# Half of the probability transposes by DMA, 4-byte weighing in two column groups, and scores two tiles ahead in a two-layer graph network kernel

## The edit

- **Tiles 0 to 3 of a unit** are no longer transposed on PE. ACT copies `probs` to a 2-byte high part `d_hi`, POOL subtracts it to get the low part `d_lo` (`low_part`), and SP issues one DMA transpose for each, `d_hi` to `pt_hi` and `d_lo` to `pt_lo`: eight for a unit, 128 x 1024 elements each. `pt_hi` and `pt_lo` hold one half, not two. The factor that `hi` and `lo` applied goes into the exponent through a small DVE addition (`shift`).
- **Tiles 4 to 7** are transposed on PE into banks 4 and 5 alone. DVE copies them out as they are, in 4 bytes (`copy`), in place of `hi` and `lo`.
- **Weighing half 1** takes `pt` in 4 bytes: 8 products with 64 output rows, even ones to partitions 0 to 63 and odd ones to 64 to 127. Their features `xs`, high plus low part, are summed on POOL.
- **Scores** go to banks 0 and 1 or 2 and 3 in turn, and PE issues those of tile `t+2`.
- **`make_h`** writes node half 0 to partitions 0 to 63 and half 1 to 64 to 127 of one bank, 64 output rows each.
- All heads' weights are loaded once (`w_heads`), and POOL copies a head's to `w2` (`next_weights`).
- In L0 a few semaphores are merged.

The diff, cut to its core:

```diff
-        probs = sb("probs", [P, 2, N])
-        pt_hi = sb("pt_hi", [P, 2, T, HALF], FP16)
-        pt_lo = sb("pt_lo", [P, 2, T, HALF], FP16)
+        probs = sb("probs", [P, 4, N])
+        pt_hi = sb("pt_hi", [P, T, HALF], FP16)
+        pt_lo = sb("pt_lo", [P, T, HALF], FP16)
+        pt = sb("pt", [P, T, HALF])
...
         neg_max = sb("neg_max", [P, 2])
+        shift = sb("shift", [P, 2])
+        d_hi = sb("d_hi", [P, 4, N], FP16)
+        d_lo = sb("d_lo", [P, 4, N], FP16)
...
             for half in range(2):
-                sp.dma_start(w2[half * F:half * F + F, :], a["Wh"][0]).then_inc(s("w2_in"), 16)
-            with sp.Fori(1, B * HEADS) as head:
-                sp.wait_ge(s("projected"), 2 * head + 1)
-                for half in range(2):
-                    sp.dma_start(w2[half * F:half * F + F, :], a["Wh"][bass.ds(head % HEADS, 1)].rearrange("a f d -> (a f) d")).then_inc(s("w2_in"), 16)
+                sp.dma_start(w_heads[half * F:half * F + F], a["Wh"].rearrange("h f d -> f h d")).then_inc(s("w2_in"), 16)
+
+            def turn(v, t):
+
+                where = (slice(None), slice(None), slice(t * P, t * P + P))
+                if t == 0:
+                    sp.wait_ge(s("pv"), 8 * v + 4)
+                    sp.nop(nofuse=True)
+                sp.wait_ge(s("d_hi"), 4 * v + t + 1)
+                sp.nop(nofuse=True)
+                sp.dma_start_transpose(pt_hi[where], d_hi[:, t, :]).then_inc(s("turned"), 16)
+                sp.wait_ge(s("d_lo"), 4 * v + t + 1)
+                sp.nop(nofuse=True)
+                sp.dma_start_transpose(pt_lo[where], d_lo[:, t, :]).then_inc(s("turned"), 16)
+
+            with sp.Fori(0, B * HEADS + B) as v:
+                for t in range(BY_DMA):
+                    turn(v, t)
...
             def exp(v, t):
 
-                act.wait_ge(s("masked"), 8 * v + t + 2)
+                if t < BY_DMA:
+                    act.wait_ge(s("shift"), 4 * v + t + 1)
+                    if started(v):
+                        act.wait_ge(s("pT"), 4 * v + t - 3)
+                else:
+                    act.wait_ge(s("masked"), 8 * v + t + 2)
+                    act.wait_ge(s("d_lo"), 4 * v + t - 3)
                 if t % 4 == 0:
                     act.wait_ge(s("rinv"), 2 * v + t // 4 + 1)
-                act.wait_ge(s("pT"), 8 * v + t + 1)
-                act.activation(probs[:, t % 2, :], masked[:, t % 2, :], ACT.Exp, scale=-1.0, bias=neg_max[:, t % 2:t % 2 + 1],
+                act.nop(nofuse=True)
+                act.activation(probs[:, t % 4, :], masked[:, t % 2, :], ACT.Exp, scale=-1.0, bias=(shift if t < BY_DMA else neg_max)[:, t % 2:t % 2 + 1],
                                accum_out=sums[:, t:t + 1]).then_inc(s("probs"), 1)
...
             def hi(v, t):
 
-                if t % 4 == 0:
-                    act.wait_ge(s("pv"), 4 * (2 * v + t // 4) + 4)
-                act.wait_ge(s("pT"), 8 * v + t + 3)
-                act.activation(pt_hi[:, t // 4, :, t % 4 * P:t % 4 * P + P],
-                               ps[:, 2 + 2 * (t % 2):4 + 2 * (t % 2), :].rearrange("p a (m n) -> p (a m) n", n=P), ACT.Copy, scale=PSC).then_inc(s("hi"), 1)
+                act.wait_ge(s("probs"), 8 * v + t + 3)
+                if t == 0 and started(v):
+                    act.wait_ge(s("turned"), 128 * v)
+                act.nop(nofuse=True)
+                act.activation(d_hi[:, t, :], probs[:, t, :], ACT.Copy).then_inc(s("d_hi"), 1)
...
             def scores(v, t, out_unit):
 
-                pe.wait_ge(s("masked"), 8 * v + t + 1)
+                if started(v) or t > 0:
+                    pe.wait_ge(s("masked"), 8 * v + t)
                 if t % 4 == 0:
                     pe.wait_ge(s("y_out"), 2 * v + t // 4 + 1)
                 for part, y in enumerate((y_hi, y_lo)):
                     for c in range(2):
-                        last = nc.tensor.matmul(ps[:, c, :], at(y, v % 2, slice(t * P, t * P + P)),
+                        last = nc.tensor.matmul(ps[:, 2 * (t % 2) + c, :], at(y, v % 2, slice(t * P, t * P + P)),
                                                 at(ax, batch_of(v, out_unit), slice(c * HALF, c * HALF + HALF)),
                                                 start=(part == 0), stop=(part == 1), skip_group_check=True)
                 last.then_inc(s("scores"), 1)
 
-            def transpose(v, t):
+            def turn(v, t):
+
                 pe.wait_ge(s("probs"), 8 * v + t + 3)
-                pe.wait_ge(s("lo"), 8 * v + t + 1)
+                if started(v) or t > BY_DMA:
+                    pe.wait_ge(s("copied"), 4 * v + t - BY_DMA)
                 for m in range(T):
-                    last = nc.tensor.transpose(ps[:, 2 + 2 * (t % 2) + m // 4, m % 4 * P:m % 4 * P + P], probs[:, t % 2, m * P:m * P + P], ident[:])
+                    last = nc.tensor.transpose(ps[:, 4 + m // 4, m % 4 * P:m % 4 * P + P], probs[:, t % 4, m * P:m * P + P], ident[:])
                 last.then_inc(s("pT"), 1)
 
             def weigh(v, cc, part, out_unit):
 
                 if part == 0:
-                    pe.wait_ge(s("hi"), 4 * (2 * v + cc) + 4)
                     pe.wait_ge(s("osum"), 2 * v + cc + 1)
-                for m in (2 * part, 2 * part + 1):
-                    nc.tensor.matmul(ps[:, 6, :], at(x2, batch_of(v, out_unit), m, slice(0, P)), pt_hi[:, cc, m, :], start=(m == 0), stop=False)
-                if part == 0:
-                    pe.wait_ge(s("lo"), 4 * (2 * v + cc) + 6)
-                for m in (2 * part, 2 * part + 1):
-                    last = nc.tensor.matmul(ps[:, 6, :], at(x2, batch_of(v, out_unit), m, slice(0, P)), pt_lo[:, cc, m, :], start=False, stop=(m == T - 1))
+                    if cc == 0:
+                        pe.wait_ge(s("turned"), 128 * v + 128)
+                    else:
+                        pe.wait_ge(s("copied"), 4 * v + 4)
+                        pe.wait_ge(s("xs"), v + 1)
+                if cc == 0:
+                    for w in (pt_hi, pt_lo):
+                        for m in (2 * part, 2 * part + 1):
+                            last = nc.tensor.matmul(ps[:, 6, :], at(x2, batch_of(v, out_unit), m, slice(0, P)), w[:, m, :],
+                                                    start=(w is pt_hi and m == 0), stop=(w is pt_lo and m == T - 1), skip_group_check=True)
+                else:
+                    for i in range(2):
+                        last = nc.tensor.matmul(ps[i * F:i * F + F, 6, :], xs[:, 2 * part + i, :], pt[:, 2 * part + i, :], start=(part == 0), stop=(part == 3), skip_group_check=True)
                 last.then_inc(s("pv"), 1)
...
             def project(v, cc, out_unit):
                 pe.wait_ge(s("normed"), 2 * v + cc + 3)
                 if not out_unit:
-                    pe.wait_ge(s("w2_in"), 32 * v + 32)
+                    pe.wait_ge(s("w2"), v + 1)
...
-            def make_h(q, cc):
-
-                pe.wait_ge(s("cat"), 2 * HEADS * q + 2 * HEADS + cc + 1)
-                for h in range(HEADS):
-                    last = nc.tensor.matmul(ps[:, 7, :], w_out[:, h, :], cat[:, h, cc * HALF:cc * HALF + HALF], start=(h == 0), stop=(h == HEADS - 1))
-                last.then_inc(s("h_made"), 1)
+            def make_h(q, part):
+
+                if part == 0:
+                    pe.wait_ge(s("cat"), 2 * HEADS * q + 2 * HEADS + 2)
+                for h in range(HEADS // 2 * part, HEADS // 2 * part + HEADS // 2):
+                    for cc in range(2):
+                        last = nc.tensor.matmul(ps[cc * F:cc * F + F, 7, :], w_out[:, h, 0:F], cat[:, h, cc * HALF:cc * HALF + HALF],
+                                                start=(h == 0), stop=(h == HEADS - 1), skip_group_check=True)
+                if part == 1:
+                    last.then_inc(s("h_made"), 2)
 
             def unit(v, first=False, last=False, out_unit=False, h_batch=None, late=False, prev_out=None, next_out=None, back=()):
                 o = out_unit
                 prev_out = o if prev_out is None else prev_out
                 next_out = o if next_out is None else next_out
                 for t in range(T):
-                    if t < 7:
-                        scores(v, t + 1, o)
+                    if t < 6:
+                        scores(v, t + 2, o)
                     elif not last:
-                        scores(v + 1, 0, next_out)
-                    if t >= 5:
-                        weigh(v, 0, t - 5, o)
-                    elif not first:
-                        weigh(v - 1, 0 if t == 0 else 1, 3 if t == 0 else t - 1, prev_out)
-                    transpose(v, t)
+                        scores(v + 1, t - 6, next_out)
+                    if t >= 6:
+                        weigh(v, 0, t - 6, o)
+                    elif t < 4 and not first:
+                        for cc, part in (((0, 2), (0, 3)), ((1, 0),), ((1, 1),), ((1, 2), (1, 3)))[t]:
+                            weigh(v - 1, cc, part, prev_out)
```

(62 more changed lines are left out.)

97 lines of the change are left out of this document (60 added, 37 removed).

## The program it belongs to

```python
def gat_layer(x, graph, W, b):
    h = x @ W
    s = jnp.einsum('bnd,bmd->bnm', h, h) * graph
    s = jnp.where(s == 0.0, NEG_INF, s)
    a = jax.nn.softmax(s, axis=2)
    return jnp.einsum('bnm,bmd->bnd', a, h) + b
heads = jax.vmap(lambda W, b: gat_layer(flow_x, graph, W, b))(Wh, bh)
cat = jnp.moveaxis(heads, 0, 2).reshape(B, N, H * D)
x = jax.nn.leaky_relu(cat, negative_slope=0.01)
out = gat_layer(x, graph, W_out, b_out)
return jax.nn.leaky_relu(out, negative_slope=0.01)
```

## Baseline

| | |
|---|---|
| Time, median of 3 runs | 2372.31 us (2370.73 to 2374.44) |
| The profiled execution's own time | 2372.16 us |
| Its span, first to last instruction | 2370.3 us |
| PE busy | 2171.8 us, 92% |
| DVE busy | 1910.3 us, 81% |
| ACT busy | 1632.6 us, 69% |
| POOL busy | 672.3 us, 28% |
| TensorE clock granted, mean | 0.967 of full speed |

### Its profile

One profiled execution on the slowest core, in us unless ns is written; L12 is line 12 of the kernel. 1 busy time (PEld: TensorE's weight loads), 2 busy tenths in 40 slices (PEclk: granted clock), 3 DMA queues, 4 the chain that ended last, 5 costly groups with the idle time before them and its releaser, 6 DMA issues.

```text
span 2370.3 us, 40511 instructions
## 1 busy us (share of the span) xinstructions
PE 2171.8 (92%) x11886; PEld 1298.1 (55%) x11886; DVE 1910.3 (81%) x2686; ACT 1632.6 (69%) x2406; POOL 672.3 (28%) x393
## 2 busy tenths in 40 slices
PE   4977764599999999999999999999999999999995
PEld 3533221366656665665666566566656655665663
DVE  3558996788868886886888688788868878886887
ACT  3214452588868886886888688678868877886884
POOL 0027996022222222221222122222222222221222
PEclk8979997799999999999999999999999999999997
DMA  7000000000000000000000000000000000000001
...
DMA packets 36354, 19.56 MB, mean 8 GB/s; under 512 B 25680, under 2 KB 34128, under 8 KB 36304
## 3 DMA queue, kind: packets, MB, share of 16 engines
...
...
## 4 chain that ended last, share of the span: by engine, by line
PE 80%; issue 6%; DVE 6%; POOL 4%; ACT 2%; SPq 1%; DMA 1%; DVEq 0%; POOLq 0%; ACTq 0%
PE ps L779 20%; PE ps L788 20%; PE ps L797 10%; PE ps L801 10%; PE ps L815 5%; PE ps L829 5%; PE ps L808 3%; PE ps L596 2%; POOL adjT L1493 2%; POOL tmp_d L1489 2%; DVE masked L1306 1%; PE ps L822 1%; PE ps L823 1%; DVE y_lo L1331 1%; DMA tmp_d<-in_adj 1%
## 5 line engine op out<-in xcount | busy, mean ns | idle before, releaser
L1306 DVE CUSTOM_DVE_ANT_0 masked<-ps,adj_mask,cur_scale 128x1024 f32<-128x1024 f32 x576 | 737.7, 1281 | 206.1 <-PE ps L779 194.3
L416 ACT ACTIVATE probs<-masked,neg_max 128x1024 f32<-128x1024 f32 x576 | 661.9, 1149 | 337.3 <-DVE neg_max L1306 337.2
L1313 DVE SCALAR_TENSOR_TENSOR pt_lo<-ps,pt_hi 128x1024 f16<-128x1024 f32 x576 | 702.5, 1220 | 1.5 <-ACT pt_hi L424 1.5
L1530 POOL TENSOR_SCALAR zm<-zc 128x512 f32<-128x512 f32 x144 | 276.4, 1920 | 1448.2 <-ACT zc L441 1160.4
L788 PEld LDWEIGHTS ps<-ident,probs 128*128 128x128 f32 x4608 | 539.7, 141 | 113.3 <-ACT probs L416 3.0
L788 PE MATMUL ps<-ident,probs 128*128 128x128 f32 x4608 | 597.4, 273 | 0.9 <-ACT probs L416 0.9
L424 ACT ACTIVATE pt_hi<-ps 128x1024 f16<-128x1024 f32 x576 | 578.1, 1004 | 0.0
L779 PE MATMUL ps<-ax,y_hi 128*128 (+1 forms) x1152 | 344.1, 380 | 3.7 <-DVE neg_max L1306 2.6
L779 PE MATMUL ps<-ax,y_lo 128*128 (+1 forms) x1152 | 343.1, 379 | 0.0
L797 PE MATMUL ps<-pt_hi,x 128*128 128x512 f16 x1152 | 342.6, 379 | 0.0
L801 PE MATMUL ps<-pt_lo,x 128*128 128x512 f16 x1152 | 342.6, 379 | 0.0
...
## 6 DMA issues: line engine op xcount, KB each, us to landing
...
w<-in_Wh SPq DMA_DIRECT2D x128, 32.0 KB, 2.0
x_nat<-in_x SPq DMA_DIRECT2D x8, 256.0 KB, 7.3
...
w_all<-in_WhT ACTq DMA_DIRECT2D x2, 256.0 KB, 6.0
w_out<-in_W_out ACTq DMA_DIRECT2D x2, 256.0 KB, 7.2
mask_t<-in_HT SPq DMA_DIRECT2D x2, 256.0 KB, 7.1
```

The costliest lines, as they stand in the source:

```text
L416: act.activation(probs[:, t % 2, :], masked[:, t % 2, :], ACT.Exp, scale=-1.0, bias=neg_max[:, t % 2:t % 2 + 1], accum_out=sums[:, t:t + 1 ...
L1306: nc.vector.tensor_tensor_reduce(out=masked[:, t % 2, :], in0=ps[:, 0:2, :].rearrange("p a b -> p (a b)"), in1=adj_mask[:, t, :], scale=cu ...
L1313: nc.vector.scalar_tensor_tensor(pt_lo[where], ps[:, 2 + 2 * (t % 2):4 + 2 * (t % 2), :].rearrange("p a (m n) -> p (a m) n", n=P), PSC, pt ...
L1530: g.tensor_scalar(zm[:, cc, :], zc[:, cc, :], 0.0, -0.99, ALU.min, ALU.mult).then_inc(s("zm"), 1)
```

## Expected

PE's own work was taken to bound the kernel: 2372.2 - 172 (72 units from 24.40 to 22.0 us) - 55 (output projection) = 2145 us. Range 2070 to 2560; the likeliest case, chance 0.48, by itself 2070 to 2220.

## Measured

Faster: a run takes 5.2% less time than it did.

The changed kernel takes **2246.85 us** (median of 4 runs, 2245.62 to 2249.1) against 2371.52 us for the kernel before (2366.65 to 2374.44): a ratio of 0.948, 95% interval 0.946 to 0.950. That is 125 us faster, where the forecast had 227 us (2145 us). The time is within the whole range, 2070 to 2560, and 27 us above the likeliest case's own range, which ended at 2220.

What follows compares the result with a forecast made beforehand.

Steps and rivals of the forecast that it cites:

- Transposes, -3.48: On PE, per unit: four of eight tiles lose their transposes, 4 x 0.87 = 3.48 us less.
- Weighing in column pairs for nothing: Half 1's eight 4-byte products run in pairs on two column halves of PE's array, 3.44 us, costing nothing extra.
- Switching, 0.4: Changing the division of PE's array around three blocks of weighing products costs 0.4 us a unit; upper end 1.0.
- New waits on PE, 0.7: PE waits for DVE's masks, copies and small results in tiles 4 to 6: 0.7 us a unit, between 0 and 0.9.
- Nobody exceeds PE: Per unit, DVE's 17.6, ACT's 17 and POOL's 17.4 us all fit beside PE's 22.0.
- Output projection, -55: On PE, 128 products alone at 0.86 us become 64 pairs on the column halves: 55 us less in all.
- The DMA window: SP's transposes make a unit at least 8.2 + 8i + l us: spacing i 1.40, last landing l 2.0, spare 0.6.
- B: SP's DMA transposes become the bound, slower: 2562 us if they go 2.2 us apart; chance 0.27.
- C: SP's eight DMA transposes of a unit run one after the other, 7.3 us apart: 5355 us; chance 0.03.
- D: The column halves of PE's array don't run together: a unit is 25.5 us, the time 2449; chance 0.03.
- A: The DMA window is a little short, PE waits in tile 6: 2274 us with transposes 1.7 apart; chance 0.14.
- E: POOL holds the unit: differences at 1.5 times 2.36 us make its chain 24.3, the time 2310; chance 0.05.

Runs made afterwards that it cites:

- experiment 8: Changed kernel with both products of each pair of half 1's weighing sent to the same column half of the array: 2465.24 us.
- experiment 9: Changed kernel with only one pair of half 1's eight weighing products left: 2281.02 us; with ACT copying half of d_hi's columns as well: 2254.82 us.
- experiment 1: Changed kernel with y_lo ahead of the copy of tile 4 on DVE in every unit: 2217.52 us.
- experiment 2: On top of experiment 1, PE's transposes of the inverse sums moved ahead of tile 5's transposes of probs: 2218.33 us.
- experiment 4: Changed kernel without DMA transposes of the low part, PE weighing the high part twice: 2242.51 us.
- experiment 7: Changed kernel where SP issues the transposes of tiles 1, 2 and 3 only when those of the tile before have landed: 2621.34 us.

## Looking back

### Why the prediction was half right

- **Transposes, -3.48: right.** L830 has 2304 products, half of before, at 0.87 a tile.
- **Weighing in column pairs for nothing: right.** Four passes take 1.0, eight 1.9; without it a unit is 3.13 us longer (experiment 8).
- **Switching, 0.4: too low, 0.85 left over.** 23.57 less 1.80 of waits is 21.77 of PE's own, against 24.40 - 3.48 = 20.92. The Trainium skill, TensorEngine Tiling (Array Packing), section Tiling Modes, says that changing the mode drains the engine; the estimate of 1.0 that the prediction took from it is nearer than the 0.4 taken. The time doesn't hang on it: with two of the blocks gone (experiment 9) the unit is the same.
- **New waits on PE, 0.7: the step that failed.** It was priced by comparing sums, DVE's 8.2 us against PE's 7.3 in tiles 4 to 6, and it came to 1.80: 1.44 in those tiles and 0.36 in tiles 1 to 3. What PE waits for is not DVE's sum but a hand-over. From the end of the transposes of tile 4 (1016.66) the copy, `y_lo` and the mask follow one another on DVE, and PE can go on with the next unit's scores only at 1020.34, 3.68 us later; beside that it has 2.24 us of its own, and 1.44 are left. DVE's idle 3.12 us just before don't help, as the copy can't start earlier. The 0.36 comes from tiles 0 to 3, where **"Nobody exceeds PE"**, by totals of 17 to 18 us of DVE and ACT against 22, had nothing to say: ACT is busy there for 11.04 of 11.67 us, and PE waits for its `zc` (0.19) and, by the order of the waits, for its `osum` (0.17). Without waits PE would have made 21.8 us, below the forecast's 22.0. Experiments 1, 2 and 9 show it from three sides: work taken out of the hand-over counts in full, work shifted into a wait of PE counts nothing, and work taken off PE in tiles 1 to 3, where ACT ends last, counts nothing.
- **Output projection, -55: right,** 58 by the batches.
- **The DMA window: it fits, but by luck.** i was 1.40, and most issues are 1.34 to 1.44 apart; l was 2.0 and is 3.2 to 3.3, longer by 1.3, with 10.6 us from first to last issue. The window is 8.2 + 10.6 + 3.3 = 22.1 us, or 22.5 by the 1.1 us to spare, which is more than the forecast's unit of 22.0: only because the unit is longer than forecast is it not binding at 23.57. At 22.77 it is close to binding. Experiments 4 and 7 show both sides. The Trainium skill, DMA: Bandwidth & Descriptors, section Latency and other measured facts, has 261 GB/s for DMA transposes in one kernel, an estimate of 1.0 us for each; here they are 1.34 apart at best, so that page was the optimistic end.
- **POOL:** 2.36 was taken for a difference, and L1593 has 2.14; it sets nothing.
- **Rivals:** B, C, D are refuted by the rows above. A's time (2274) is the nearest, but its mechanism isn't there. E comes nearest to the cause, as a chain beside PE, but through POOL. None of them named a ring through ACT, PE and DVE.

The Trainium skill, Perfetto Trace Analysis, section Identifying Performance Opportunities, says that improving a kernel generally means improving its most-contended engine. PE is the busiest here, 22.16 of a plain unit's 23.57 us, and experiment 9 takes 2.6 of them away in tiles 1 to 3 for nothing, so for that work the measurement decides against the rule.
